# Turn 0 of a two-layer adjacency attention kernel reordered: block-wise W_lin products, group 2 in tiles, masks by affine select

**Trace summary.** How to read it: one execution, slowest core, us unless ns; L and a number is a source line. 1 busy time by engine, 2 the same in 40 slices (tenths; PEclk the granted TensorE clock), 3 DMA queues, 4 the chain that set the end, 5 groups by cost and what they waited for, 6 DMA issues and landing times.

```text
span 131.8 us, 1827 instructions; the slowest of 8 cores (130.3 to 131.8 us)
## 1 busy us (share of the span) xinstructions
PE 116.0 (88%) x676; PEld 105.7 (80%) x676; DVE 98.5 (75%) x217; ACT 52.0 (39%) x98; POOL 17.7 (13%) x32
## 2 busy tenths in 40 slices
PE   5758999959999999999999999999999799999300
PEld 5637998838998888899988878999999699998100
DVE  0486869799587866957684696676949999976992
ACT  3044455222453712873462457525622115224000
POOL 5413001975000003000000300000003000100020
PEclk9985699999999999999999999999999999999955
DMA  4796993796000000000000000000000000600033
GB/s 119 173 264 116 291 323 60 200 335 234 0 2 0 5 0 0 2 0 0 0 5 0 0 0 0 0 5 0 0 0 0 0 7 0 239 0 0 0 119 119
DMA packets 8136, 8.63 MB, mean 65 GB/s; under 512 B 1216, under 2 KB 8128, under 8 KB 8128
## 3 DMA queue, kind: packets, MB, share of 16 engines
q1 hardware_dynamic: 8128, 8.52, 22.2%
HBM read 6.95 MB, written 1.57 MB: 65 GB/s over the span
## 4 chain that ended last, share of the span: by engine, by line
PE 73%; DVE 12%; DMA 5%; issue 2%; POOL 2%; SPq 2%; ACT 1%; DVEq 0%; POOLq 0%
PE bank L319 31%; PE bank L364 19%; PE bank L388 13%; PE bank L418 6%; DMA w_raw<-_L_gnn_W_lin_turned_dram 5%; DVE z L631 2%; PE bank L288 2%; DVE z L743 2%; DVE z L750 2%; POOL x_rstd L956 2%; PE bank L271 2%; DVE x_bn L623 1%; SPq L225 1%; DVE z L760 1%; DVE nT L652 1%
## 5 line engine op out<-in xcount | busy, mean ns | idle before, releaser
L319 PE MATMUL bank<-hT,w 128*128 128x512 f32 (+1 forms) x270 | 53.2, 350 | 1.4 <-DVE nT L652 1.4
L319 PEld LDWEIGHTS bank<-hT,w 128*128 128x128 f32 x270 | 43.6, 188 | 8.0 <-DVE nT L652 1.6
L364 PE MATMUL bank<-w,hT 128*128 128x384 f32 x144 | 30.3, 359 | 0.9 <-ACT w L492 0.5
L364 PEld LDWEIGHTS bank<-w,hT 128*128 128x128 f32 x144 | 26.4, 201 | 1.7 <-ACT w L492 1.0
L513 ACT ACTIVATE nT<-bank 128x512 fp32r<-128x512 f32 (+1 forms) x30 | 15.3, 511 | 29.3 <-PE bank L319 29.3
L652 DVE TENSOR_TENSOR nT<-bank,nT 128x512 fp32r<-128x512 f32 (+1 forms) x30 | 17.1, 578 | 9.1 <-ACT nT L513 8.8
L388 PE MATMUL bank<-nT,hT 128*128 128x256 f32 x144 | 18.6, 284 | 0.8 <-DVE z L743 0.8
L388 PEld LDWEIGHTS bank<-nT,hT 128*128 128x128 f32 x144 | 17.9, 191 | 1.1 <-issue 1.1
L961 POOL TENSOR_TENSOR c_std<-c_mv,half_pow 128x4 f32<-128x4 f32 (+1 forms) x5 | 4.4, 882 | 90.7 <-DVE c_mv L713 90.7
L519 ACT ACTIVATE h_lin<-lin_full 128x384 fp32r<-128x384 f32 x15 | 7.9, 525 | 10.3 <-DVE lin_full L658 10.1
L418 PE MATMUL bank<-h_lin,expT 128*128 128x386 f32 (+1 forms) x48 | 10.3, 343 | 0.2
(11 more groups left out here) (53 smaller groups left out, 100.2 us busy)
## 6 DMA issues: line engine op xcount, KB each, us to landing
w_raw<-in_L_gnn_W_left_dram SPq DMA_DIRECT2D x2, 576.0 KB, 9.4
w_raw<-in_L_gnn_W_right_dram SPq DMA_DIRECT2D x2, 576.0 KB, 11.0
out_dram<-z SPq DMA_DIRECT2D x3, 384.0 KB, 2.5
x_in<-in_x_dram SPq DMA_DIRECT2D x4, 192.0 KB, 3.9
x_in<-in_x_dram SPq DMA_DIRECT2D x1, 768.0 KB, 12.6
w_raw<-_L_gnn_W_lin_turned_dram SPq DMA_DIRECT2D x3, 192.0 KB, 5.5
w_raw<-_L_gnn_W_lin_turned_dram SPq DMA_DIRECT2D x1, 576.0 KB, 8.9
adjT<-in_adj_turned_dram SPq DMA_DIRECT2D x2, 256.0 KB, 10.1
```

The costliest lines, as they stand in the source:

```text
L319: mm = pe.matmul(project_bank(k, first, end), w[ws][:, layer, m, o, c * 128:(c + 1) * 128], hT[g][hs][:, o, first * S:end * S], start=(i = ...
L364: mm = pe.matmul(linear_bank(t, b)[:, 0:H], hT[g][hs][:, c, b * S:(b + 1) * S], w[ws][:, layer, LIN, c, :], start=(i == 0 and not own_bias ...
```

**Old kernel.**

| what | before |
|---|---|
| time, median of 3 runs | 134.31 us (134.25 to 134.8) |
| time of the profiled execution | 133.51 us |
| its span, slowest core | 131.8 us (cores 130.3 to 131.8) |
| TensorE matmul busy | 116.0 us, 88% |
| VectorE busy | 98.5 us, 75% |
| ScalarE busy | 52.0 us, 39% |
| GpSimd busy | 17.7 us, 13% |
| granted TensorE clock, mean by core | 0.948 to 0.983 |
| share of TensorE in the chain that ended last | 73% |

**Task.**

```python
h = max(layernorm(x, eps=1e-5), 0)                 # x: 64 x 128 x 384, fp32
for l in range(2):
    left, right = h @ W_left[l].T, h @ W_right[l].T
    u_left  = h @ left.T  / sqrt(384)
    u_right = h @ right.T / sqrt(384)
    u = u_left * triu(adj, 0) + u_right * triu(adj, 1).T
    e = exp(u) * adj
    attention = e / (sum(e, axis=2) + 1e-10)
    h_lin = h @ W_lin[l].T + b_lin[l]
    h = relu(layer_norm(attention @ h_lin) * a[l] + b[l])   # std with ddof=1, eps 1e-3
out = x + h
```

**Modification.**

- Loads: the order is x tiles 0 and 1, W_lin blocks 0 and 1, x tile 2, W_lin block 2, x tile 3; x of group 2 comes as four tiles with a semaphore each; the rows used only in layer 1 are loaded last.
- x of group 1: the epsilon is added by DVE instead of GpSimd, and GpSimd raises tiles 2 and 3 separately; DVE normalises tiles 0 and 1 before any work on tile 2.
- x of group 2: its power is taken in two halves, and ACT normalises it (scale and bias of an activation) instead of DVE.
- TensorE: the first two linears run side by side, block by block of W_lin; linears 2 and 3 follow, and all four stand ahead of the projections. The transposes of group 2 follow projections 1 to 4. The scores of turn 0 take each 128-row block as its left and right projections are split.
- Later turns: scores go block by block too, with a wait for each block.
- Masks: GpSimd selects the triangles from the adjacency (affine select) in place of a product with `tri`; the factor 1/sqrt(384) moves into the exponential's scale.

```diff
+            load_x0(0)
+            load_x0(1)
+            load_lin0(0)
+            load_lin0(1)
+            load_x0(2)
+            load_lin0(2)
+            load_x0(3)
+            load_raw(1)
+            load_raw(2)
             for b in range(GROUP):
-                load_x0(b)
-            for c in range(CH):
-                sp.dma_start(w_raw[:, 0, c], W_lin_turned[0][c * 128:(c + 1) * 128, :]).then_inc(lin0_loaded[c], 16)
-            load_raw(1)
-            sp.dma_start(bias_row[:, 0], b_lin[0:1, :].to_broadcast([128, H])).then_inc(bias_loaded, 16)
-            load_raw(2)
-            sp.dma_start(x_in[1][:, :, :], x_g[1]).then_inc(x1_loaded, 16)
+                sp.dma_start(x_in[1][:, b, :], x_g[1][:, b]).then_inc(x1_loaded[b], 16)
+                if b == 1:
+                    sp.dma_start(bias_row[:, 0], b_lin[0:1, :].to_broadcast([128, H])).then_inc(bias_loaded, 16)
...
@@ TensorE, project
-                if t == 0 and k == 1:
-                    pe.wait_ge(linear_full, 3)
-                elif t > 0 or k >= 3:
+                if t == 0 and k < 3:
+                    pe.wait_ge(xturn_lo, k + 2)
+                else:
                     pe.wait_ge(project_lo, blocks_done(t, k, first) - 3)
...
+            def first_linears():
+                def product(b, hs, ws, c, start=False, stop=False):
+                    return pe.matmul(linear_bank(0, b)[:, 0:H], hT[0][hs][:, c, b * S:(b + 1) * S],
+                                     w[ws][:, 0, LIN, c, :], start=start, stop=stop)
+
+                for c in range(CH):
+                    pe.wait_ge(weight_hi[0], c + 1)
+                    for b in range(2):
+                        if c == 0:
+                            wait_hT(0, HI, b)
+                        product(b, HI, HI, c, start=(c == 0))
+                    for b in range(2):
+                        if c == 0:
+                            wait_hT(0, LO, b)
+                        product(b, LO, HI, c)
+                    if c == 1:
+                        for low in range(2):
+                            pe.wait_ge(lin0_lo[low], 1)
+                            for b in range(2):
+                                product(b, HI, LO, low)
+                x_turn(0, 2)
+                pe.wait_ge(lin0_lo[2], 1)
+                for b in range(2):
+                    product(b, HI, LO, 2, stop=True).then_inc(linear_mm, 1)
...
+            def first_scores():
+
+                for u in range(PAIRS):
+                    pe.wait_ge(linear_full, 3 + u)
+                    for c in range(CH - 1):
+                        pe.wait_ge(project_lo, blocks_done(0, CH + c))
+                        score_part(0, u, 2 * u, c)
+                pe.wait_ge(project_lo, blocks_done(0, BLOCKS - 1))
+                for u in range(PAIRS):
+                    score_part(0, u, 2 * u, CH - 1)
+                for u in range(PAIRS):
+                    for c in range(CH):
+                        mm = score_part(0, u, 2 * u + 1, c)
+                    mm.then_inc(score_mm, 1)
...
             warm(WARM)
             x_turn(0, 0)
+            warm(2)
+            x_turn(0, 1)
             warm(1)
-            x_turn(0, 1)
-            linear(0, 0)
-            x_turn(0, 2)
-            x_turn(0, 3)
-            linear(0, 1)
-            linear(0, 2)
+            first_linears()
+            linear(0, 2, turn_within=(0, 3))
+            linear(0, 3)
             for k in range(BLOCKS):
                 project(0, k)
-                if k >= 3:
-                    x_turn(1, k - 3)
-            linear(0, 3)
-            x_turn(1, 3)
-            for p in range(PAIRS):
-                scores(0, p)
+                if 1 <= k <= GROUP:
+                    x_turn(1, k - 1)
+            first_scores()
...
@@ ScalarE
+            def x_normalise(b):
+
+                act.wait_ge(x_shifted, b // 2 + 1)
+                act.activation(z[1][:, b, :], x_in[1][:, b, :], ACT.Identity, bias=x_shift[:, b:b + 1],
+                               scale=x_rstd[:, 1, b:b + 1]).then_inc(x_normed, 1)
...
@@ VectorE, its order in turn 0
-            x_statistics(0, 0)
-            x_moment(0, 0)
-            x_statistics(0, 1)
-            x_moment(0, 1)
-            x_statistics(0, 2)
-            x_normalise(0, 0)
...
+            for b in range(2):
+                x_statistics(0, b)
+                x_moment(0, b)
+                x_epsilon(0, b, b + 1)
+            x_normalise(0)
+            x_normalise(1)
             first_linear_weight(0)
             x_turn(0, 0)
+            x_turn(0, 1)
+            x_statistics(0, 2)
...
+            weight(2)
+            x_shift_of(0, 2, GROUP + 1)
+            x_statistics(1, 2)
+            x_moment(1, 2)
+            project(0, 0)
+            x_statistics(1, 3)
+            x_moment(1, 3)
+            x_epsilon(1, 2, 4)
...
-            project(0, 0)
-            weight(2)
-            for b in range(GROUP):
-                x_normalise(1, b)
-                if b in (1, 3):
-                    project(0, 1 + b // 2)
...
@@ GpSimd, masks
-                pool.tensor_tensor(mask[:, g, :, 0, :], adjT[:, g], tri_of[0], ALU.mult).then_inc(mask_made, 1)
-                pool.tensor_tensor(mask[:, g, :, 1, :], adj_in[:, g], tri_of[1], ALU.mult).then_inc(mask_made, 1)
+                for m, (source, base, step) in enumerate(((adjT, 0, -1), (adj_in, -1, 1))):
+                    pool.affine_select(out=mask[:, g, :, m, :], in_=source[:, g], compare_op=ALU.is_ge, fill=0.0,
+                                       base=base, pattern=[[0, GROUP], [step, 128]],
+                                       channel_multiplier=-step).then_inc(mask_made, 1)
```

More of the change, by code:

```diff
@@ L100, in adj_gnn_kernel @@
         x_rstd = sb("x_rstd", [128, GROUPS, GROUP])
+        x_shift = sb("x_shift", [128, GROUP])
         c_bn = sb("c_bn", [128, GROUP, 6])
@@ L154, in adj_gnn_kernel @@
         vec_loaded = sem("vec_loaded")
+        row_loaded = sem("row_loaded")
         bias_hi = sem("bias_hi")
@@ L160, in adj_gnn_kernel @@
         weight_lo = sems("weight_lo", len(WEIGHTS))
+        lin0_lo = sems("lin0_lo", CH)
         const_base = sem("const_base")
@@ L168, in adj_gnn_kernel @@
         x_scale = sem("x_scale")
+        x_shifted = sem("x_shifted")
         x_normed = sem("x_normed")
@@ L210, in adj_gnn_kernel @@
         block = ctx.enter_context(nc.Block())
-        VECS = 16 * 5
+        VECS = 16 * 2
+        ROWS = 16 * 3
         OUT_PARTS = ((out_done, 1, 0, 0, 2), (out_done, 2, 0, 2, 4), (out_done, 3, 1, 0, 2), (out_done, 4, 1, 2, 3),
@@ L244, in _ @@
                 sp.dma_start(b_col[:, :], ln_b[0].rearrange("(c p) -> p c", p=128)).then_inc(vec_loaded, 16)
-            sp.dma_start(a_row[:, :], ln_a[1:2, :].to_broadcast([128, H])).then_inc(vec_loaded, 16)
-            sp.dma_start(b_row[:, :], ln_b[1:2, :].to_broadcast([128, H])).then_inc(vec_loaded, 16)
             load_adj(1)
+            sp.dma_start(bias_row[:, 1], b_lin[1:2, :].to_broadcast([128, H])).then_inc(row_loaded, 16)
+            sp.dma_start(a_row[:, :], ln_a[1:2, :].to_broadcast([128, H])).then_inc(row_loaded, 16)
+            sp.dma_start(b_row[:, :], ln_b[1:2, :].to_broadcast([128, H])).then_inc(row_loaded, 16)
             for n in range(RAWS, len(WEIGHTS)):
-                sp.wait_ge(weight_lo[n - RAWS], CH if n == RAWS else 1)
+                if n == RAWS:
+                    for c in range(CH):
+                        sp.wait_ge(lin0_lo[c], 1)
+                else:
+                    sp.wait_ge(weight_lo[n - RAWS], 1)
                 load_raw(n)
@@ L322, in project, with linear @@
                 mm.then_inc(project_mm, 1)
-            def linear(t, b):
+            def linear(t, b, turn_within=None):
                 layer, g = layer_of(t), group_of(t)
@@ L353, in linear @@
                 for hs, ws in WEIGHTS_LAST if t == 0 else PASSES:
+                    if i == 2 * CH and turn_within is not None:
+                        x_turn(*turn_within)
                     if t == 0 and ws == HI:
@@ new lines, in score_part @@
+            def score_part(t, u, b, c):
+                first = units(t)[u][0]
+                for i, (hs, ns) in enumerate(PASSES):
+                    mm = pe.matmul(score_bank(t, u)[:, (b - first) * 2 * S:(b - first + 1) * 2 * S],
+                                   hT[group_of(t)][hs][:, c, b * S:(b + 1) * S],
+                                   nT[ns][:, c, b, :, :].rearrange("p m i -> p (m i)"),
+                                   start=(c == 0 and i == 0), stop=(c == CH - 1 and i == 2))
+                return mm
@@ L370, in scores @@
             def scores(t, u):
                 first, end = units(t)[u]
[L372 to L380, removed]
+                if t < LAST:
                     pe.wait_ge(ctx_normed_dve, 2 * (t - 1) + u + 1)
@@ L384, in scores @@
                 for b in range(first, end):
[L385 to L392, removed]
+                    for c in range(CH):
```

(128 more changed lines are left out.)

37 lines of the change are left out of this document (10 added, 27 removed).

**Outcome.** New time over old: 0.9631, so faster.

The changed kernel takes 129.25 us (median of 4 runs, 128.93 to 130.4) against 134.41 us for the kernel before: a ratio of 0.9631, 95% interval 0.9577 to 0.9685, or 5.0 us less by the ratio.

What follows compares the result with a forecast made beforehand. TensorE was taken to bound the kernel from about 10 us on, so reaching turn 1 earlier sets the gain. Terms 1.3 + 0.6 + 1.4 - 0.3 = 3.0 us gave 131.3 us, range 129.4 to 133.4.

Steps and rivals of the forecast that it cites:

- The start: Turn 0: tiles 0 and 1 normalised first and W_lin block 0 loaded third start products 2.0 us earlier, 1.3 us counted.
- I count 1.3 us: Start of turn 0: of 2.0 us won, some is lost while products wait for W_lin's second and third blocks.
- The stop between projections: Turn 0: the 1.39 us stop goes as group 2's normalisations move from VectorE to ScalarE; 1.4 us counted whole.
- The clock: Before 16 us: shorter TensorE gaps may keep more of the clock; half speed cost about 2.5 us, 0.6 us counted.
- The loss at the scores: After projection 5: only first score blocks hide its split, and VectorE's list is tight in the projections; 0.3 us lost.
- The other side: Turn 0: TensorE stops for W_left or group 2's x, VectorE splits late; all terms lost, 135.2 us; slower had chance 0.05.

Runs made afterwards that it cites:

- front of the change alone: Kernel before with new x and W_lin load order, tiles 0 and 1 normalised first, first two linears by blocks; fourth linear late, group 2 and masks unchanged: 133.61 us, ratio 0.9893.

**Why the direction was right and the gain was put too low.**

The forecast said that TensorE bounds the kernel, that turn 0 alone counts, and that it would reach turn 1 about 3 us earlier by an earlier start, less time at half clock and a stop removed, less a small loss at the scores. The measured time is 129.25 us against 134.41 (ratio 0.9631, interval 0.9577 to 0.9685).

**The main cause.** TensorE does the same 116.0 us of matmuls in both kernels, and from the first projection of turn 1 to the end of the span it is 92.0 us in both (core 7; 91.8 to 92.1 on all cores of both). It starts turn 1 earlier, 35.0 against 38.9 us in the median core, because its first product comes 2.25 us earlier and it has hardly a wait left until then: on core 7 two, 0.4 and 0.3 us. Two parts of the new order carry most of it: with the first two linears one after the other instead of by blocks of W_lin the changed kernel loses 3.3 of the 5.0 us, and with the fourth linear behind the projections 2.2 us.

**The start: right in kind, too small.** The forecast put the first product at about 7.5 us (7.43 measured, median of 8 cores) but took off 0.7 us of the 2.0 for waits on later blocks of W_lin. Nothing was lost: with all four linears done TensorE is still 2.2 us ahead. The failed step is "I count 1.3 us". (Two warming products were added, not one as the forecast had it; TensorE would stand idle there.) The block order is what keeps the start: the changed kernel with the same products batch by batch took 132.79 us (ratio 0.9877), with waits of 0.6, 0.8 and 1.34 us for blocks of W_lin, and with the clock at its lower level on three cores.

**The stop between projections: right, 1.7 us instead of 1.4.** Between the end of the linears and turn 1 the lead grew from 2.2 to 3.9 us. The stop shows as a wait of 1.39 us, but it costs about 1.6: in the kernel before the projection starts 1.87 us after the transpose ahead of it (26.75 and 28.62 us on core 7), against 0.25 us where nothing stops (30.83 and 31.08). With it went waits of 0.24 to 0.43 us ahead of a transpose on three of eight cores.

```profile
26.75 0.49 PE L271 MATMUL bank<-ident,z 128*128 128x128 f32 x3
...
30.83 0.49 PE L271 MATMUL bank<-ident,z 128*128 128x128 f32 x3
31.08 2.34 PE L319 MATMUL bank<-hT,w 128*128 128x512 f32 x9
```

The forecast named VectorE's normalisations of group 2 beside GpSimd's work and put the cure down to ScalarE. The runs showed that the masks cure it too: with the affine selects alone the kernel was 1.9 to 2.4 us quicker (ratios 0.986 and 0.9818), with ScalarE alone 1.6 us (0.9883), since there the shift that ScalarE needs is held for 1.22 us beside a mask product and a wait of 0.7 to 1.6 us remains. The two engines hold each other: two normalisations took 2.79 us beside two products of 1.29 and 1.38 us, 1.49 us beside selects of 0.64 and 0.74 us, and 0.86 us beside none. The Trainium skill says of it, in "SBUF — State Buffer", section "SBUF: two separate sides", that VectorE in a mode with two ports or with two inputs in SBUF, and GpSimd, take a shared pair of ports exclusively, whole instruction by whole instruction. The trace agrees in part: the power that started with VectorE's two-input subtraction (0.01 us ahead) took 2.27 us and ended 0.9 us after it; but the one that started 0.09 us ahead took 1.05 us and did not hold the subtraction, which took 1.35 us beside it and 1.36 us with GpSimd idle. Which of the two is held, and for how long, is taken from these rows and not from the rule.

**The clock: about the right size, on the cores that end last; not isolated.** The forecast gave 0.6 us for less time at half speed. The fall did go: between 6 and 45 us no core of the profiled execution after falls to the lower level, and five of eight did before. What a fall took depended on its length and place:

| cores, kernel before | at the lower level (0.50) | turn 1 starts | span |
|---|---|---|---|
| 0, 3, 4 | never | 38.8 to 39.0 us | 130.8 to 131.0 us |
| 1, 2 | 3.4 us, from 8.9 and 8.6 us | 38.3 and 38.7 us | 130.3 and 130.7 us |
| 5, 7 | 6.8 us, from about 9 us | 39.8 us | 131.8 us |
| 6 | 3.4 us, from 27.3 us, right behind the stop | 39.65 us | 131.6 us |

So with a short fall in the stretch where TensorE waits for loads no loss shows, and with a long one it is 0.9 us, not the half of its 6.8 us. Core 6 had begun its projections 1 us before the cores without a fall and needed 1.8 us more up to turn 1, 1.4 of them in one projection (3.77 against 2.36 us). These three cores are the slowest, and the slowest core sets the time. Over the 18 executions of before the slowest core had a mean granted clock under 0.96 in 11, against 48 of all 144 cores, and the slowest core stood 1.45 us above the median core; in the changed kernel no core of 48 is under 0.97, and it stands 0.4 us above. That is a comparison of cores; no run changed the clock alone, and late loads were seen on slow cores too. The forecast read about 5 us at half speed on core 7, where it was 6.8 us.

**The loss at the scores: 0.15 us instead of 0.3.** TensorE has no wait between the last projection and turn 1, so the scores of the finished blocks cover the last split. But from the first score product to turn 1 it is 4.55 us on every core, against 4.40 us before.

**The other side.** The forecast's strongest way to a slower kernel was that an earlier TensorE would wait for W_left and x of group 2, with VectorE's list held by them. That mechanism is real. With the front of the change alone the kernel took 133.61 us (ratio 0.9893): of the 1.9 us that TensorE was ahead at the projections, 0.25 us was left at turn 1 in the median core. One core waited 2.65 us for W_left, another 0.9 us behind a VectorE that sat 1.2 us for x of group 2; seven cores stopped 0.37 to 0.49 us for VectorE's sum of a linear. What the forecast did not see is that the fourth linear answers this: it needs nothing new and runs in front of the projections for 1.66 us. With that linear and its sum put back behind them the changed kernel took 131.61 us (ratio 0.9795), 2.2 us more, with waits of 0.4 to 1.6 us for the first normalised tile of group 2 and of 0.7 us for the bank of the tile ahead. The forecast held the move for a cost at the scores; it is one of the largest parts of the gain.

The parts do not add up to the whole: front alone 1.4 us, masks alone 1.9 to 2.4 us, together at most 3.8 of 5.0 us. The early start pays fully only with the fourth linear behind it. The masks and ScalarE's normalisations both attack the one stop; what each is worth once the other is there was not measured.

**What to carry to other kernels.**

While operands are still landing, order the products by the block that arrives, and put work that needs nothing new directly in front of the first product that needs a late load; a start won without that is given back at the next load. When a small VectorE or GpSimd instruction takes far longer than its like, look at what the other of the two runs at that moment: a shorter form there can be worth as much as moving the work to ScalarE. And read the clock's price by where the fall lies and on which core: it can be nothing where the engine waits anyway, and still set the time of the slowest core.

**What the runs showed of the hardware that was not expected.**

- GpSimd's power of 128x4 elements took 1.01 to 1.06 us when it started 0.09 to 0.36 us before a two-input VectorE instruction of 1.35 us, and 2.27 us when it started 0.01 us before it. One semaphore wait more or less ahead of it decided between the last two, on all 8 cores alike. A power of 128x2 elements that started 0.17 us behind such an instruction took 1.74 us, against 0.70 us without one; this stands in the changed kernel on all 8 cores.
- The mask of 128x512 elements took GpSimd 1.29 us as a product of two tensors and 0.64 us as an affine select of one. The Trainium skill's "GPSIMD Engine Reference", section "Engine selection", says that two-input elementwise work runs about half as fast on GpSimd as on VectorE and one-input work about at line rate; no run here makes the mask on VectorE, but the trace agrees with two inputs costing GpSimd twice the time of one.
- Splits of projections, which read one operand from PSUM, were not held: 0.68 us beside a mask product (core 0 of the kernel before), 0.66 to 0.69 us elsewhere.
- The price of a fallen clock depends on where it falls: by comparison of cores nothing for 3.4 us and 0.9 us for 6.8 us at the lower level in a stretch where TensorE waits for loads, 1.4 us on one projection alone (3.77 against 2.36 us) where TensorE has no waits, and 1.2 us on eight products alone (2.9 against 1.7 us) with the first two linears one after the other.
